# Two cross-attention layers: softmax denominators by a transposing sum on VectorE and a small matmul

**Profiler page.** How to read it: one execution, slowest core, us unless ns; L and a number is a source line. 1 busy time by engine, 2 the same in 40 slices (tenths; PEclk the granted TensorE clock), 3 DMA queues, 4 the chain that set the end, 5 groups by cost and what they waited for, 6 DMA issues and landing times.

```text
span 1172.2 us, 16954 instructions
## 1 busy us (share of the span) xinstructions
PE 1127.7 (96%) x5056; PEld 783.6 (67%) x5056; DVE 794.3 (68%) x1098; ACT 680.7 (58%) x1166; POOL 558.9 (48%) x400
## 2 busy tenths in 40 slices
PE   6997888999999999999999999999999999999988
PEld 6896545666666666766666666676666666666656
DVE  7563487767676567777786777767676766667763
ACT  4452585656555565656665666656565656656551
POOL 1001354555555454555655465555454554555562
PEclk9998899999999999999999999999999999999999
DMA  8887355354454536364655656363556445463534
GB/s 257 289 280 210 91 119 132 78 154 92 126 148 117 162 83 163 74 155 108 180 146 140 171 122 156 74 162 82 145 124 174 102 115 132 98 145 82 121 72 134
DMA packets 100776, 161.65 MB, mean 138 GB/s; under 512 B 18384, under 2 KB 42064, under 8 KB 100688
## 3 DMA queue, kind: packets, MB, share of 16 engines
q1 hardware_dynamic: 99712, 158.42, 52.9%
q10 hardware_dynamic: 912, 2.12, 0.5%
q0 software_dynamic: 64, 0.03, 0.0%
HBM read 69.75 MB, written 23.13 MB: 79 GB/s over the span
## 4 chain that ended last, share of the span: by engine, by line
PE 89%; DMA 4%; DVE 3%; SPq 2%; issue 2%; POOL 1%; ACT 1%; DVEq 0%; ACTq 0%; POOLq 0%
PE bank L535 30%; PE bank L431 29%; PE bank L517 9%; PE bank L484 5%; PE bank L497 5%; PE bank L454 4%; PE bank L526 3%; PE bank L464 2%; DMA qa<-qa 2%; SPq L275 1%; PE bank L507 1%; DVE qb L765 1%; DMA res<-Wv 1%; DVE mred L822 1%; DMA res<-Wk 1%
## 5 line engine op out<-in xcount | busy, mean ns | idle before, releaser
L923 POOL TENSOR_TENSOR fold<-fold,probs 64x512 f32<-64x512 f32 x256 | 378.9, 1480 | 476.6 <-ACT fold L663 457.6
L822 DVE TRANSPOSE_TENSOR_REDUCE mred<-bank 128x16 f32<-128x512 f32 x256 | 167.8, 693 | 164.1 <-PE bank L484 163.0
L595 ACT CAST qa<-bank 64x512 fp32r<-64x512 f32 x256 | 148.7, 581 | 223.9 <-PE bank L431 220.7
L535 PE MATMUL bank<-o_hi,wo_hi 128*128 128x512 f32 x512 | 224.0, 438 | 3.4 <-DVE res L861 1.9
L535 PE MATMUL bank<-o_lo,wo_hi 128*128 128x512 f32 x512 | 201.5, 393 | 0.0
L535 PE MATMUL bank<-o_hi,wo_lo 128*128 128x512 f32 x512 | 200.4, 391 | 0.0
L930 POOL TENSOR_TENSOR o_lo<-o_f,o_hi 128x512 fp32r<-128x512 f32 x128 | 170.8, 1335 | 34.0 <-ACT o_hi L677 16.1
L535 PEld LDWEIGHTS bank<-o_hi,wo_hi 128*128 128x128 f32 x512 | 96.0, 187 | 129.0 <-issue 73.8
L765 DVE TENSOR_TENSOR qb<-bank,qa 64x512 fp32r<-64x512 f32 x256 | 171.2, 669 | 6.9 <-ACT qa L595 3.0
L677 ACT CAST o_hi<-o_f 128x512 fp32r<-128x512 f32 x128 | 79.5, 621 | 159.8 <-DVE o_f L841 159.4
L663 ACT COPY fold<-probs 64x512 f32<-64x512 f32 x256 | 158.5, 619 | 11.3 <-PE bank L526 5.8
(11 more groups left out here) (82 smaller groups left out, 1198.9 us busy)
## 6 DMA issues: line engine op xcount, KB each, us to landing
bc<-rec SPq DMA_DIRECT2D x124, 256.0 KB, 3.6
qa<-qa SPq DMA_DIRECT2D x128, 128.0 KB, 2.2
qb<-qa SPq DMA_DIRECT2D x128, 128.0 KB, 2.3
x_f<-xT SPq DMA_DIRECT2D x32, 256.0 KB, 3.3
res<-xT SPq DMA_DIRECT2D x32, 256.0 KB, 3.6
x_d<-res SPq DMA_DIRECT2D x32, 256.0 KB, 3.4
x_f<-x_d SPq DMA_DIRECT2D x32, 256.0 KB, 3.3
res<-x_d SPq DMA_DIRECT2D x32, 256.0 KB, 3.4
```

The costliest lines, as they stand in the source:

```text
L535: mm = pe.matmul(out_bank(u + t)[:, :], wt[:, hf, u % 4 + t, kk, :], oo[:, 4 * hf + kk, :], start=(kk == 0 and n == 0), stop=(kk == 3 and ...
L595: nc.scalar.copy(qa[0:D, buf, h, :], q_bank(k)[h * D:(h + 1) * D, :]).then_inc(qhi_done, 1)
L822: nc.vector.tensor_reduce(mred[:, buf, 16 * h:16 * h + 16], lg_ps[buf][h][:, :].rearrange("p (b q) -> p b q", q=32), AX_X, ALU.max, apply_ ...
L923: nc.gpsimd.tensor_tensor(fold[at, k % 4, :], fold[at, k % 4, :], probs[at, k % 2, h, :], ALU.add).then_inc(fold_done, 1)
```

**Starting point.**

| what | value |
|---|---|
| time, median of 3 runs (lowest to highest) | 1169.17 us (1168.26 to 1172.04) |
| the profiled execution: its time, its span | 1173.99 us, 1172.2 us |
| busy share: TensorE, VectorE, ScalarE, GpSimd | 96%, 68%, 58%, 48% |
| chain that ended last: TensorE, DMA, VectorE, SyncE's queue | 89%, 4%, 3%, 2% |
| VectorE, transposing maximum of 128x512 from PSUM (L822), 256 times | 693 ns each |
| VectorE, multiplication by the reciprocals (L841), 124 times | 1042 ns each |
| VectorE, reciprocal of 128x512 (L848), 32 times | 3357 ns each |
| ScalarE, copy of half the exponentials (L663), 256 times | 619 ns each |
| GpSimd, addition of the halves (L923), 256 times | 1480 ns each |
| broadcast of the reciprocals, 256 KB, 124 times | 3.6 us from issue to landing |

**Reference program.**

```python
q = hidden_states @ Wq; k = encoder_hidden_states @ Wk; v = encoder_hidden_states @ Wv
# split into 16 heads of 64
logits = jnp.einsum('bhqd,bhkd->bhqk', q, k) * scale
logits = logits + col_bias[None, None, :, :]   # masked penalty on some tokens
probs = jax.nn.softmax(logits, axis=-1)
out = jnp.einsum('bhqk,bhkd->bhqd', probs, v)
out = out @ Wo + bo + residual
```

**Patch.** VectorE sums the exponentials over blocks of 32 keys with a reduction whose input is transposed in blocks of 32x32: it writes 128 partitions x 16 elements for each head, so that four pairs fill a 128x128 tile. One matmul with that tile as weights and a 128x32 matrix that adds the four blocks of partitions gives the sums of eight heads as 128x32. The reciprocal is taken in this form. Four transfers then lay it in rows of 512, each row four times, and one transfer for each pair broadcasts the rows to 128 partitions, into one of four buffers. The multiplication by the reciprocals goes from VectorE to GpSimd; the copies, the additions and the matmuls with ones are gone.

```diff
             def denominators(n):
-                pe.wait_ge(fold_done, 8 * n + 8)
+                pe.wait_ge(ds_done, 8 * n + 8)
                 need(pe, rec_done, n)
-                for j in range(4):
-                    mm = pe.matmul(sum_ps[32 * j:32 * j + 32, :], ssel[:, :], fold[:, j, :], start=True, stop=True)
-                mm.then_inc(sum_done, 1)
+                pe.matmul(sum_ps[:, 0:32], dsum[:, n % 2, :], comb[:, :], start=True, stop=True).then_inc(sum_done, 1)
...
             def exps(k):
                 need(act, pv_done, k - 1)
-                need(act, fold_done, 2 * k - 2)
+                need(act, ds_done, 2 * k - 2)
...
-            def halves(k):
...
-                for h in range(2):
-                    act.wait_ge(p_done, 2 * k + h + 1)
-                    nc.scalar.copy(fold[h * D:(h + 1) * D, k % 4, :], probs[(1 - h) * D:(2 - h) * D, k % 2, h, :])\
-                      .then_inc(half_done, 1)
...
-            def folds(k):
...
-                    nc.gpsimd.tensor_tensor(fold[at, k % 4, :], fold[at, k % 4, :], probs[at, k % 2, h, :],
-                                            ALU.add).then_inc(fold_done, 1)
...
+            def sums(k):
+                need(dve, sum_done, k // 4 - 1)
+                for h in range(2):
+                    dve.wait_ge(p_done, 2 * k + h + 1)
+                    nc.vector.tensor_reduce(dsum[:, k // 4 % 2, 32 * (k % 4) + 16 * h:32 * (k % 4) + 16 * h + 16],
+                                            probs[:, k % 2, h, :].rearrange("p (b q) -> p b q", q=32), AX_X, ALU.add,
+                                            apply_transpose=True).then_inc(ds_done, 1)
             def reciprocals(n):
                 dve.wait_ge(sum_done, n + 1)
-                for b in range(2):
-                    need(dve, bc_in[b], 16 * 2 * n)
-                nc.vector.reciprocal(rec[:, :], sum_ps[:, :]).then_inc(rec_done, 1)
+                need(dve, row_in, 64 * n)
+                nc.vector.reciprocal(rec[:, :], sum_ps[:, 0:32]).then_inc(rec_done, 1)
...
+            def rows_of(n):
+                sp.wait_ge(rec_done, n + 1)
+                for i in range(4):
+                    need(sp, bc_in[i], 16 * n)
+                for r in range(4):
+                    sp.dma_start(row_t[r:32:4, :], rec[:, :]).then_inc(row_in, 16)
             def spread(k):
                 i, n = k % 4, k // 4
-                sp.wait_ge(rec_done, n + 1)
-                if k >= LAST - 4:
-                    sp.wait_ge(x_lo_done, XT * TOTAL)
-                    dst, done = x_f[:, i, :], bcl_in[i]
-                else:
-                    need(sp, on_done, k - 1)
-                    dst, done = bc[:, k % 2, :], bc_in[k % 2]
-                sp.dma_start(dst,
-                             rec[32 * i:32 * i + 32, :].unsqueeze(1).to_broadcast([32, 4, Q])).then_inc(done, 16)
+                if k < 4:
+                    sp.wait_ge(v_out, 16 * B * LAYERS)
+                sp.wait_ge(row_in, 64 * (n + 1))
+                need(sp, on_done, k - 3)
+                sp.dma_start(bc[:, i, :], row_t[8 * i:8 * i + 8, :].unsqueeze(1).to_broadcast([8, 16, Q]))\
+                  .then_inc(bc_in[i], 16)
...
             for k in STEPS:
                 if ok(k + 2):
                     dup_q(k + 2)
-                if 0 <= k - NORM + 1 < LAST - 4:
-                    spread(k - NORM + 1)
-                if k == LAST:
-                    for j in range(LAST - 4, LAST):
-                        spread(j)
+                if k % 4 == 1 and ok(k - 5):
+                    spread(k - 5)
+                    spread(k - 4)
+                if k % 4 > 1 and ok(k - 4):
+                    spread(k - 4)
...
                     store_y(u)
+                if k > 0 and k <= LAST and k % 4 == 0:
+                    rows_of(k // 4 - 1)
                 if PAIRS <= k < LAST + PAIRS and s < XT:
                     load_res(c - 1, s)
...
-            def normalise(k):                    # VectorE
...
-                nc.vector.tensor_tensor(o_f[:, k % OBUF, :], o_f[:, k % OBUF, :], by, ALU.mult).then_inc(on_done, 1)
+            def normalise(k):                    # GpSimd, ahead of o_low(k)
+                pool.wait_ge(bc_in[k % 4], 16 * (k // 4 + 1))
+                pool.wait_ge(oun_done, k + 1)
+                nc.gpsimd.tensor_tensor(o_f[:, k % OBUF, :], o_f[:, k % OBUF, :], bc[:, k % 4, :], ALU.mult).then_inc(on_done, 1)
...
+                link(nc.vector.tensor_tensor(comb[:, :], ident[:, 0:32], ident[:, 32:64], ALU.add))
+                for n in (64, 96):
+                    link(nc.vector.tensor_tensor(comb[:, :], comb[:, :], ident[:, n:n + 32], ALU.add))
```

More of the change, by code:

```diff
@@ L78, in two_cross_attentions @@
         probs = sb("probs", [P, 2, 2, Q], F32)
-        fold = sb("fold", [P, 4, Q], F32)
+        bc = sb("bc", [P, 4, Q], F32)
         o_f = sb("o_f", [P, OBUF, Q], F32)
@@ L85, in two_cross_attentions @@
         w_st = sb("w_st", [P, WBUF, 4, P], F32)
-        rec = sb("rec", [P, Q], F32)
-        bc = sb("bc", [P, 2, Q], F32)
+        row_t = sb("row_t", [P, Q], F32)
+        v_st = sb("v_st", [P, 2, Q], F32)
+        dsum = sb("dsum", [P, 2, P], F32)
+        rec = sb("rec", [P, 32], F32)
         mred = sb("mred", [P, 2, 32], F32)
@@ L91, in two_cross_attentions @@
         warm = sb("warm", [P, 1], F32)
-        ssel = sb("ssel", [P, 32], F32)
+        comb = sb("comb", [P, 32], F32)
         bo_s = sb("bo_s", [P, LAYERS, XT], F32)
@@ L103, in two_cross_attentions @@
         k_lo = qa[:, :, :, :].rearrange("p a b n -> p (a b n)")
-        v_s = [bc[:, :, :], fold[:, 2:4, :]]
-        tok = rec
-        ind = fold[:, 0:2, :].rearrange("p a n -> p (a n)")
+        v_s = [v_st[:, :, :], bc[:, 2:4, :]]
+        tok = row_t
+        ind = bc[:, 0:2, :].rearrange("p a n -> p (a n)")
         ind_a, ind_b, ind_n = (ind[:, i * T:(i + 1) * T] for i in range(3))
@@ L110, in two_cross_attentions @@
         row_s = ind[:, 3 * T + 64:3 * T + 128]
-        ints = fold[:, 2, :].bitcast(I32)
+        ints = bc[:, 2, :].bitcast(I32)
         ext = o_f[:, 4, 0:LAYERS * T].rearrange("p (l t) -> p l t", l=LAYERS)
@@ L159, in two_cross_attentions @@
         pv_done = sem("pv_done")
-        half_done = sem("half_done")
-        fold_done = sem("fold_done")
+        ds_done = sem("ds_done")
         sum_done = sem("sum_done")
@@ L164, in two_cross_attentions @@
         rec_done = sem("rec_done")
-        bc_in = [sem(f"bc_in{i}") for i in range(2)]
-        bcl_in = [sem(f"bcl_in{i}") for i in range(4)]
+        row_in = sem("row_in")
+        bc_in = [sem(f"bc_in{i}") for i in range(4)]
         on_done = sem("on_done")
@@ L188, in two_cross_attentions @@
                 TILES.append((None, n // 8))
-        BIAS_STEPS = 3 + 4 + 3 + 4
+        BIAS_STEPS = 3 + 3 + 4 + 3 + 4
         DVE_CONSTS = BIAS_STEPS + LAYERS * (2 * NI + 2 + 2)
-        POOL_CONSTS = 10
+        POOL_CONSTS = 7
         L1 = NCH * PAIRS
@@ L327, in _ @@
                     sp.wait_ge(ext_out, 16 * LAYERS)
-                    sp.wait_ge(pool_c, 8)
+                    sp.wait_ge(pool_c, 5)
                     load_k(0, 0)
@@ L697, in _ @@
                     copy_o(k - 1)
-                if ok(k):
-                    halves(k)
                 if ok(k - NORM):
@@ L831, in full_max @@
                                         AX_X, ALU.max, negate=True).then_inc(mrow_done, 1)
-            def normalise(k):
[L834 to L840, removed]
-                nc.vector.tensor_tensor(o_f[:, k % OBUF, :], o_f[:, k % OBUF, :], by, ALU.mult).then_inc(on_done, 1)
+            def sums(k):
[5 more added lines that the diff above has]
+                                            apply_transpose=True).then_inc(ds_done, 1)
             def reciprocals(n):
                 dve.wait_ge(sum_done, n + 1)
-                for b in range(2):
-                    need(dve, bc_in[b], 16 * 2 * n)
-                nc.vector.reciprocal(rec[:, :], sum_ps[:, :]).then_inc(rec_done, 1)
+                need(dve, row_in, 64 * n)
+                nc.vector.reciprocal(rec[:, :], sum_ps[:, 0:32]).then_inc(rec_done, 1)
             def add_out(u):
@@ L877, in _ @@
                     split_x(k // PAIRS + 1)
-                if ok(k - NORM):
-                    normalise(k - NORM)
+                if ok(k):
+                    sums(k)
                 if k > 0 and k <= LAST and k % 4 == 0:
@@ L892, in _ @@
             nc.gpsimd.memset(warm[:, :], 0.0).then_inc(pool_c, 1)
-            nc.gpsimd.memset(ssel[:, :], 1.0).then_inc(pool_c, 1)
+            pool.wait_ge(pool_c, 3)
+            nc.gpsimd.memset(kb[EXT:P, :, :].bitcast(F32), 0.0).then_inc(pool_c, 1)
             pool.wait_ge(pool_c, 4)
[L896 to L901, removed]
             nc.gpsimd.memset(kb[EXT:EXT + 1, :, :].bitcast(F32), 1.0).then_inc(pool_c, 1)
@@ L910, in _ @@
             nc.gpsimd.memset(qa[EXT:P, :, :, :].bitcast(F32), 0.0).then_inc(pool_c, 1)
```

(15 more changed lines are left out.)

**Outcome.** Slower: a run takes 29.2% more time than it did.

The changed kernel takes 1511.76 us (median of 4 runs, 1509.76 to 1514.04) against 1170.61 us for the kernel before: a ratio of 1.2916, 95% interval 1.2891 to 1.2941.

The account below looks back on a forecast made before the run. The prediction took TensorE, busy 96% of the span, to bound the kernel where the change acts. Its terms, -22 - 5 + 10 = -17 us, gave 1152 us, range 1140 to 1163; chance of faster 0.87.

Parts of the forecast that it names:

- Elsewhere the queue has slack: SyncE's queue outside the steps that reload keys: the four more transfers per group were given no cost.
- The strongest way to a slower time: SyncE's queue waits for reciprocals and laid rows; query copies 1.5 us late at 32 groups: +48 us, about 1195; slower 0.07.
- The sums: TensorE's chain, every four pairs: eight passes of 1.00 us go, one matmul of 0.3 us comes; net -22 us.
- VectorE lighter, no new bound: VectorE loses a 1.04 us multiplication per pair and 3.36 us reciprocal per four, gains two 0.69 us sums per pair.
- The end: Last 53 us, TensorE busy 44.76: waits for the last pair's two folds and the steps before shrink, about -5 us.
- The row transfers in SyncE's queue: Where keys are reloaded, four more issues, about 2.2 us in three to six places, delay copies of the queries: +10 us.
- in 7 such places: Places before the change where TensorE idles 15.7 us in all, as SyncE's issues at key reloads delay copies of the queries.

**Why the prediction was wrong.**

The forecast was 1152 us, 1140 to 1163 us; measured were 1511.8 us, against 1170.6 us before.

**The main cause is the shape of one transfer.** The broadcast that lays a pair's reciprocals over 128 partitions moves the same 256 KB in 2048-byte packets as before, but reads 8 partitions 16 times each where it read 32 partitions 4 times each. With its source put back to 32 partitions, and all else of the change kept, the kernel took 1186.6 us: 325 of the 341 us. With the kernel before given the source of 8 partitions, and nothing else, it took 1390.7 instead of 1169.6 us. In the trace such a broadcast has 7 to 8 packets in flight, at 300 ns each, for five microseconds, where the kernel before had 13 to 15 and was done in two. Of the 4 KB row of maxima, issued right behind it, half of the pieces went only when the broadcast was over. TensorE needs that row for the second logits matmul of every pair and stood still before it for 281 us instead of 3 us; 223 us of this stand in 31 waits, each behind two broadcasts that the change issues in one step ahead of the row. With the row issued ahead of the broadcasts, and their source left at 8 partitions, the kernel still took 1320.3 us, so the order alone is not the cause.

**A part of the loss is the clock.** In a 6.8 us wait TensorE's granted clock fell from 1.00, and over the next 9.1 us of work it was 0.81, a mix of 2.4 and 1.2 GHz. TensorE's busy time grew by 61 us, from 1127.7 to 1189.1 us, although the matmuls of the sums had become 19 us shorter; the product with V went from 618 to 746 ns a matmul. By the trace 174 us of the busy time ran at 1.2 GHz, 13 us before. Half of the difference, 80 us, estimates what the clock cost, from above: the two matmuls behind a wait also take 0.70 us instead of 0.45 us at a granted clock of 1.00.

**The step that failed** is "Elsewhere the queue has slack", that is, outside the steps that reload keys the added and moved transfers were given no cost. The forecast counted the added issues at the reloads and gave the broadcast no term, as if it were unchanged. Its bytes and its packets are; its source pattern, which stands in the diff, is not, and that cost 325 us. The issuing was not free there either: behind two broadcasts of one step the next issue took 4.00 us instead of 0.53 us, and so in all 31 such steps. And even with a source of 32 partitions TensorE waited 26.6 us for the row of maxima, 17 us of it at the reloads, where it had waited 2.7 us in all.

**The strongest way to a slower time that it named was another one.** It let the queue wait for the reciprocals and for the laid rows, at 48 us. In the trace SyncE waited 8.4 us in all for the reciprocals (9.1 us in the kernel before) and 0.6 us for the rows:

```profile
SPq L369 <- DVE rec L841: 8.4, 13, 0.8
...
SPq L378 <- DMA row_t<-rec: 0.6, 1, 0.6
```

**The sum itself was near, once the broadcast was wide and the order mended, in part by luck.** With the source of 32 partitions and the row of maxima issued ahead of the broadcasts, the kernel took 1148.4 us, inside the range, though it is not the kernel that was forecast. Two terms were wrong in opposite directions. Term by term:

- The sums: -22 us forecast. Their matmuls took 13.1 us there instead of 34.1 us, so -21 us. Right.
- VectorE lighter, no new bound: right; its busy time went from 794 to 735 us in the kernel after, and a sum took 673 ns where 690 ns were estimated.
- The end: -5 us forecast. TensorE's idle time in the last stretch was (1172.2 - 1120) - 44.76 = 7.4 us before, and (1146.1 - 1093) - 46.67 = 6.4 us in that kernel: -1 us. Too large: of the 7.4 us only 0.7 us waited for the folds (the additions of halves that the change removes), and about 3.3 us stood behind TensorE's last matmul.
- The row transfers in SyncE's queue: +10 us forecast, as later copies of the queries where keys are reloaded. The place was right. With the row of maxima first and all four transfers, TensorE waited 14.4 us for these copies against 9.9 us before: +4.5 us. In the old order they cost more: one transfer in place of four to lay the rows took 24 us off (1186.6 to 1162.7 us), 8.8 us of it in this wait, 6.4 us in the wait for the row of maxima and 8.7 us in TensorE's busy time. So this term has no size apart from the order. Besides, the 15.7 us of idle time that the forecast found before the change, "in 7 such places", added matmuls and weight loads that waited at the same moments; the matmuls' alone is 9.9 us in four places, and 5.2 us of it lie ahead of the first pair of the loop.
- Not in the sum at all: the order. With the wide source, the row of maxima issued behind up to two broadcasts still cost 38 us (1186.6 against 1148.4 us).

Those two kernels leave most outputs unscaled, as their rows beyond the first 32 partitions hold ones. A kernel that lays all rows over 32 partitions per pair needs more row transfers or another way, and wasn't measured; so it isn't shown that the change can be had for 1148 us.

**What to carry to other kernels.**

Price a transfer by its access pattern, not by its bytes: count the partitions of the source that it starts from. Here 256 KB out of 8 partitions ran with half the packets in flight and held up small transfers behind it for up to five microseconds. Ask also what may not be overwritten while it reads: in the kernel before, the same slow source made VectorE wait 100 us instead of 21 us. Before changing a transfer, ask which small transfer that TensorE waits for is issued next on the same queue, and issue that one first. A cheap test of a suspected pattern is to put it alone into the old kernel; here that needed one line.

**What the runs showed of the hardware.**

- A 256 KB broadcast in 2048-byte packets started its 128 packets within 1.9 us from 32 partitions, 2.6 us from 16 and 5.0 us from 8, at 177, 280 and 291 ns a packet (medians). From 16 partitions the kernel before lost 25 us (one run), from 8 partitions 221 us. Why a packet is slower when a partition is read 8 or 16 times stays open.
- An issue on SyncE's queue can itself take long: behind two broadcasts from 8 partitions the next one took 3.8 to 4.2 us in all 31 cases, against about 0.5 us in the other steps.
- VectorE's transposing sum of 128x512 float32 from SBUF lasted 673 ns in the listing by line, about as long as its transposing maximum from PSUM (694 ns).
- Of a small transfer issued behind such a broadcast, 16 of 32 pieces of 128 bytes went at 609.7 to 610.4 us, and the other 16 at 613.4 to 613.9 us, when the broadcast's 128 packets had started.
